# Moving five of eight shared-expert groups behind the routed experts, with the final gathers and rows between them

## The edit

Three shared groups (12 tiles) run before the experts and five (20 tiles) after them. The routing steps are spread over the VectorE work of the first three groups; the scatters read rows that are loaded into a ring of 8 tiles of their own. The whole sorted array is zeroed by 16 transfers during the convolution in place of the spare-row scatters. There are 79 expert tiles. All weights are packed into one array before the launch, so that a half of the shared expert's weights has the form of one expert's; they are loaded and split as experts 0 and 1 of a further round after expert 15. In the last five groups, gathers, additions, statistics, normalisation and stores of tiles are placed between the steps of the groups. The barriers around the experts are gone. Shared weights are split by ScalarE and VectorE in the first round.

```diff
+    NX = NT * TOPK + E - 1
+    NXT = NX + 1
...
+    BEFORE = 3
+    AFTER = GROUPS - BEFORE
+    EARLY = BEFORE * GT
+    PER = -(-EARLY // (AFTER - 1))
+    assert PER <= SC
+    def early_tile(k, j):
+        i = (k - 1) * PER + j
+        return i if j < PER and k < AFTER and i < EARLY else None
+    def late_tile(k, j):
+        return (BEFORE + k - 1) * GT + j
+    gathered, judged, finished = [], [], []
+    for k in range(1, AFTER + 1):
+        for j in range(SC):
+            gathered += [late_tile(k, j)] + ([early_tile(k, j)] if early_tile(k, j) is not None else [])
...
+    finished += [late_tile(AFTER, j) for j in range(GT)]
...
+        OR = 8
...
+        o_g = o_scope.enter_context(nc.sbuf_tensor("o_g", [P, OR, TOPK, D], F32))
+        o_y = o_scope.enter_context(nc.sbuf_tensor("o_y", [P, OR, D], F32))
...
+        e_ws = sbm("e_ws", [P, WR * 2 * WS], F32R)
...
+        e_y = m_x[:, 0]
+        e_h = m_h[:, :, 0:F]
+        e_hTh, e_hTl = m_hTh[:, 0:2, 0:F], m_hTl[:, 0:2, 0:F]
...
+                    for n in range(2):
+                        sp.dma_start(e_w[:, n], weights[n]).then_inc(m_win, 16)
...
+            def clear_sorted(h, u, r):
+                if u % 2 == 0:
+                    if isinstance(h, int) and h == 0:
+                        sp.wait_ge(s_zero, 1)
+                    sp.dma_start(xg[bass.ds(h * (ZT * P // 2), ZT * P)].rearrange("(n p) d -> p n d", p=P),
+                                 zeros[:].unsqueeze(1).to_broadcast([P, ZT, D])).then_inc(s_fill, 16)
...
+            def load_group(g):
+                sp.dma_start(m_x[:, g % 2], group_rows(x2r, g)).then_inc(m_xs[g % 2], 16)
+            def store_group(g):
                 sp.wait_ge(m_ad, (g + 1) * GT)
-                sp.dma_start(group_rows(x2s, g), m_x[:, u]).then_inc(m_sto[u], 16)
...
+                sp.dma_start(group_rows(x2s, g), m_x[:, g % 2]).then_inc(m_sto[g % 2], 16)
+            def stage(t):
+                if t >= AR:
+                    sp.wait_ge(r_sc[t % AR], t // AR * 16 * TOPK)
+                sp.dma_start(o_b[:, t % AR], x2r[t * P:(t + 1) * P]).then_inc(x_in[t % AR], 16)
+            for g in range(2):
+                load_group(g)
+            for t in range(AR):
+                stage(t)
+            for g in range(2, BEFORE):
+                store_group(g - 2)
+                sp.wait_ge(m_sto[g % 2], g // 2 * 16)
+                load_group(g)
+                for t in range(AR * (g - 1), min(AR * g, NT)):
+                    stage(t)
+            for t in range(AR * (BEFORE - 1), NT):
+                stage(t)
+            store_group(BEFORE - 2)
+            for u in range(AR):
+                sp.wait_ge(r_sc[u], NT // AR * 16 * TOPK)
             for t in range(XR):
                 sp.dma_start(e_x[:, t], xg[t * P:(t + 1) * P]).then_inc(e_xin[t], 16)
-            for u in range(2):
-                store_group(GROUPS - 2 + u, u, GROUPS // 2 - 1)
-            after_shared(sp)
+            store_group(BEFORE - 1)
...
+            def load_bases(t, u, r):
+                if isinstance(t, int) and t == 0:
+                    for g in range(BEFORE - 2, BEFORE):
+                        sp.wait_ge(m_sto[g % 2], (g // 2 + 1) * 16)
+                    for i in range(OR):
+                        load_base(i)
+                    if BEFORE % 2:
+                        load_group(BEFORE)
+            pipelined(sp, NX, XR, [(load_sorted, 0), (store_sorted, 5), (load_bases, 6)])
             for u in range(XR):
-                sp.wait_ge(e_sto[u], 16 * NX // XR)
-            after_experts(sp)
-            with sp.Fori(1, NT // OR) as i:
-                for u in range(OR):
-                    load_base(i * OR + u, u, i)
+                sp.wait_ge(e_sto[u], 16 * len(range(u, NX, XR)))
+            for g in range(BEFORE + BEFORE % 2, BEFORE + 2):
+                load_group(g)
+            for n, t in enumerate(finished):
+                sp.wait_ge(o_ym, n + 1)
+                sp.dma_start(rows_of_head(out.rearrange("b n d -> (b n) d"), t), o_y[:, n % OR]
+                             ).then_inc(o_sto[n % OR], 16)
+                if t + OR < EARLY:
+                    load_base(t + OR)
+                if t >= EARLY and t % GT == GT - 1 and t // GT + 2 < GROUPS:
+                    load_group(t // GT + 2)
+            for u in range(OR):
+                sp.wait_ge(o_sto[u], 16 * NT // OR)
...
+            def down_and_next(g, at, following):
+                for j in range(GT):
+                    if following:
+                        if j == 0:
+                            tile_T(g + 1, 0)
+                        if j < GT - 1:
+                            tile_T(g + 1, j + 1)
...
+            for g in range(BEFORE):
                 for j in range(SC):
+                    if g == 0 and j == SC - 1:
+                        counts()
+                    up_gate(g, j, LOADED_FIRST)
...
+                down_and_next(g, LOADED_FIRST, g + 1 < BEFORE)
...
+            for j in range(GT):
+                tile_T(BEFORE, j)
+            pe.wait_ge(e_yc, NX)
+            pe.wait_ge(e_wld, E + 2)
+            for g in range(BEFORE, GROUPS):
+                for j in range(SC):
+                    up_gate(g, j, LOADED_LAST)
+                down_and_next(g, LOADED_LAST, g + 1 < GROUPS)
...
+            def normalise_out(t):
+                n, p = finished.index(t), judged.index(t)
+                src = m_x[:, t // GT % 2, t % GT] if t >= EARLY else o_b[:, t % OR]
+                act.wait_ge(l_nm, NSEG + NT + p + 1)
+                wait(act, o_sto[n % OR], n // OR * 16)
+                nc.scalar.activation(o_y[:, n % OR], src, ACT.Identity, bias=n_nb[:, p:p + 1],
+                                     scale=n_rstd[:, p:p + 1]).then_inc(o_ym, 1)
+            group_high(BEFORE)
+            act.wait_ge(e_hT, NX)
+            act.wait_ge(e_yp, NX)
+            for k in range(1, AFTER + 1):
+                for j in range(SC):
+                    silu(BEFORE + k - 1, j)
+                    if k > 1:
+                        normalise_out(late_tile(k - 1, j))
+                    if j and early_tile(k, j - 1) is not None:
+                        normalise_out(early_tile(k, j - 1))
+                if early_tile(k, SC - 1) is not None:
+                    normalise_out(early_tile(k, SC - 1))
+                if k < AFTER:
+                    group_high(BEFORE + k)
+            for j in range(GT):
+                normalise_out(late_tile(AFTER, j))
...
+            def token_slots(k, o3):
+                step(V.tensor_tensor(lb3, pos3, o3, ALU.mult))
+                step(V.tensor_reduce(r_s0[:], lb3, AX.X, ALU.add))
+                V.tensor_copy(r_slot[:, k], r_s0[:]).then_inc(r_sl, 1)
+                dve.wait_ge(r_sl, k + 1)
...
+            logits_shifted()
+            shared_low(0)
+            shared_low(1)
+            for j in range(GT):
+                tile_low(0, j)
+            logits_biased()
+            shared_low(2)
+            for g in range(BEFORE):
                 for j in range(SC):
...
+                    if g == 0 and j == 0:
+                        choice(o13, None)
+                    if g == 0 and j == 1:
+                        choice(o23, o13)
+                    if g == 0 and j == 2:
+                        both_choices()
+                    if g == 0 and j == 3:
+                        expert_sizes()
+                    hidden(g, j)
+                    if g == 1 and j < 2:
+                        tile_experts((2 * j, 2 * j + 1))
+                    if g == 1 and j == 2:
+                        tile_tables()
+                    if g == 1 and j == 3:
+                        first_expert_low()
+                    if g == 2 and j == 0:
+                        probabilities()
+                    if g == 2 and j == 1:
+                        chosen_shares()
+                for j in range(GT):
+                    if g == 0 and j == 0:
+                        expert_starts()
+                    if g + 1 < BEFORE:
+                        if j == 0:
+                            tile_low(g + 1, 0)
+                        if j < GT - 1:
+                            tile_low(g + 1, j + 1)
+                    add_shared(g, j)
+                    if g == 0 and j == 0:
+                        token_slots(0, o13)
+                    if g == 0 and j == 1:
+                        token_slots(1, o23)
...
+            def combine(tiles):
+                rows = [m_x[:, t // GT % 2, t % GT] if t >= EARLY else o_b[:, t % OR] for t in tiles]
+                for t, x in zip(tiles, rows):
+                    q = gathered.index(t)
+                    if t < EARLY:
+                        dve.wait_ge(x_in[t % OR], BASE_IN + (t // OR + 1) * 16)
+                    dve.wait_ge(o_in[q % OR], (q // OR + 1) * 16 * TOPK)
+                    nc.vector.scalar_tensor_tensor(x, o_g[:, q % OR, 0], r_w[:, 0, t:t + 1], x, ALU.mult, ALU.add
```

(211 more changed lines are left out.)

467 lines of the change are left out of this document (198 added, 269 removed).

## What the kernel has to compute

```python
def _L0_ffn_ref(x, router_w, router_bias, Wu, Wg, Wd, Su, Sg, Sd):
    flat = x.reshape(Bx * Tx, D)
    logits = flat @ router_w.T
    scores = jax.nn.softmax(logits, axis=-1)
    _, topk_idx = jax.lax.top_k(logits + router_bias, TOPK)
    ...
    for e in range(N_EXPERTS):
        h = jax.nn.silu(flat @ Wu[e]) * (flat @ Wg[e])
        out = out + combine[:, e:e + 1] * (h @ Wd[e])
    for s in range(N_SHARED):
        out = out + jax.nn.silu(flat @ Su[s]) * (flat @ Sg[s]) @ Sd[s]
    return out.reshape(Bx, Tx, D)
x = _layernorm(x + _L0_attn_ref(x), axis=-1)
x = _layernorm(x + _L0_xattn_ref(ctx_2048, ctx_2048, x, L0_xattn_ssm_kernel, L0_xattn_D, 8), axis=-1)
x = _layernorm(x + _L0_ffn_ref(x, ...), axis=-1)
```

## Baseline

| | |
|---|---|
| median, 3 runs | 1402.92 us |
| profiled execution, time / span | 1403.17 / 1401.6 us |
| TensorE (PE) busy | 1163.0 us, 83% |
| VectorE (DVE) busy | 718.8 us, 51% |
| GpSimd (POOL) busy | 815.9 us, 58% |
| ScalarE (ACT) busy | 456.9 us, 33% |
| PE busy, 540 to 560 us | 2.48 us |
| PE busy, 900 to 1260 us | 359.03 us |
| PE busy, 1280 to 1402 us | 0.00 us |
| POOL, DVE, ACT busy, 1280 to 1402 us | 71.76, 65.96, 25.15 us |

### One profiled run, no edit

How to read it: one execution, slowest core, us unless ns; L and a number is a source line. 1 busy time by engine, 2 the same in 40 slices (tenths; PEclk the granted TensorE clock), 3 DMA queues, 4 the chain that set the end, 5 groups by cost and what they waited for, 6 DMA issues and landing times.

```text
span 1401.6 us, 27000 instructions
## 1 busy us (share of the span) xinstructions
PE 1163.0 (83%) x8520; PEld 1021.9 (73%) x8521; DVE 718.8 (51%) x2054; ACT 456.9 (33%) x776; POOL 815.9 (58%) x591
## 2 busy tenths in 40 slices
PE   6866999999989993899999997699999999991000
PEld 5656899999989993688888875588887888881000
DVE  5873777767767776733333335632322323223662
ACT  3874234324424423122222211133333333330222
POOL 5899888878877834256222346555597561005870
PEclk9997999999999996899999998799999999996555
DMA  8895444444444302146333344444655443326883
GB/s 281 280 296 145 110 112 107 117 114 103 117 118 102 100 24 83 53 197 231 120 120 120 136 179 165 135 150 158 202 195 191 157 155 112 105 92 209 293 306 119
DMA packets 98017, 213.95 MB, mean 153 GB/s; under 512 B 11312, under 2 KB 11312, under 8 KB 97952
## 3 DMA queue, kind: packets, MB, share of 16 engines
q1 hardware_dynamic: 75168, 141.86, 33.6%
q0 software_dynamic: 18432, 62.93, 12.8%
q10 hardware_dynamic: 4352, 8.39, 1.8%
HBM read 137.47 MB, written 75.66 MB: 152 GB/s over the span
## 4 chain that ended last, share of the span: by engine, by line
PE 72%; DVE 10%; POOL 6%; DMA 6%; issue 3%; ACT 1%; ACTq 0%; SPq 0%; DVEq 0%; POOLq 0%
PE ps L683 23%; PE ps L569 17%; PE ps L635 11%; PE ps L650 6%; PE ps L583 5%; DMA out<-o_y 4%; POOL o_g L1341 2%; PE ps L673 2%; PE ps L556 2%; PE ps L527 2%; POOL a_diag L1197 2%; PE ps L665 1%; PE ps L621 1%; POOL a_x L1204 1%; DMA a_xT<-in_x_segments_columns 1%
## 5 line engine op out<-in xcount | busy, mean ns | idle before, releaser
L683 PE MATMUL ps<-e_ws,e_xTh 128*128 x640 | 212.0, 413 | 21.6 <-DVE e_h L1139 10.8
L569 PE MATMUL ps<-c_kvh,c_gh 128*128 128x256 f32 (+1 forms) x640 | 201.8, 315 | 10.6 <-DVE c_za L947 10.4
L1244 POOL TENSOR_TENSOR c_kvl<-c_kv,c_kvh 128x2304 fp32r<-128x2304 f32 x32 | 165.4, 5168 | 72.6 <-ACT c_kvh L750 71.3
L569 PE MATMUL ps<-c_kvh,c_gl 128*128 128x256 f32 (+1 forms) x640 | 190.8, 298 | 0.0
L569 PE MATMUL ps<-c_kvl,c_gh 128*128 128x256 f32 (+1 forms) x640 | 190.7, 298 | 0.0
L1275 POOL DMA_INDIRECT sorted_rows<-m_x,r_slot x64 | 65.8, 1029 | 156.1 <-DMA m_x<-x_rows 113.5
L1305 POOL TENSOR_TENSOR e_ws<-e_w,one 128x3072 fp32r<-128x3072 f32 x16 | 84.9, 5308 | 119.2 <-PE ps L683 89.5
L683 PEld LDWEIGHTS ps<-e_ws,e_xTh 128*128 128x128 f32 x640 | 117.1, 193 | 44.6 <-issue 23.2
L1341 POOL DMA_INDIRECT o_g<-sorted_results,r_slot x64 | 66.3, 1037 | 127.8 <-SPq L330 109.2
L569 PEld LDWEIGHTS ps<-c_kvh,c_gh 128*128 128x128 f32 x640 | 122.6, 192 | 12.9 <-DVE c_za L947 7.5
L928 DVE TENSOR_TENSOR c_zb<-ps,c_qT 128x160 f32<-128x160 f32 (+2 forms) x384 | 70.4, 239 | 115.0 <-PE ps L569 89.7
(11 more groups left out here) (185 smaller groups left out, 2598.8 us busy)
## 6 DMA issues: line engine op xcount, KB each, us to landing
e_x<-sorted_rows SPq DMA_DIRECT2D x80, 256.0 KB, 2.7
sorted_results<-e_y SPq DMA_DIRECT2D x80, 256.0 KB, 2.0
c_kT<-in_ctx SPq DMA_DIRECT2D x32, 384.0 KB, 6.3
a_xT<-in_x_segments_columns SPq DMA_DIRECT2D x32, 256.0 KB, 4.3
a_x<-in_x_segments SPq DMA_DIRECT2D x32, 256.0 KB
x_reversed<-a_x SPq DMA_DIRECT2D x64, 128.0 KB, 3.4
c_gh<-kernel_reversed_high SPq DMA_DIRECT2D x32, 256.0 KB, 4.1
c_gl<-kernel_reversed_low SPq DMA_DIRECT2D x32, 256.0 KB, 5.4
```

Of the source, the lines that this page charges most:

```text
L569: last = nc.tensor.matmul(acc, a[:, u % 4, g], b[:, u % 2, m, lo:hi], start=(n == 0), stop=(n == 3 * (NC - c) - 1))
L683: last = nc.tensor.matmul(bank, a[:, c * P:(c + 1) * P], b, start=(n == 0), stop=(n == 3 * rows - 1))
L1244: nc.gpsimd.tensor_tensor(c_kvl[:, u % 2], c_kv[:, u % 2], c_kvh[:, u % 2].bitcast(F32), ALU.subtract).then_inc(c_kvld, 1)
```

## On the chip

New time over old: 0.9555, so faster.

The changed kernel takes 1340.2 us (median of 4 runs, 1337.63 to 1344.31) against 1403.24 us before: a ratio of 0.9555, with a 95% interval of 0.9536 to 0.9573. That is 63 us faster, where 138 us were forecast; the time lies above the range.

The account below looks back on a forecast made before the run. TensorE was taken to bound the feed-forward part except at its ends. Experts from about 684 take 378 us, to about 1064; five groups add 175 (1240), VectorE 15, the end 10: 1265 us, range 1240 to 1295.

Parts of the forecast that it names:

- The stages before the experts: Before the experts: three shared groups end near 660, sorted rows ready near 676, TensorE waits some 15 us, expert matmuls from about 684.
- The first shared matmul: Start of the first shared group: near 553 us instead of 570, no longer behind the choice of experts on VectorE.
- 64 scatters: Before the experts: slots known at about 590, then scatters at 1.03 us plus 0.3 us of issue take 83 us.
- The expert tiles: Expert stage on TensorE: 79 tiles at 4.78 us take 378 us, from about 684 to about 1064.
- The last stage: After the experts: five shared groups add 175 us, with 15 for VectorE and 10 for the last tiles' final work.
- a tight VectorE: Late groups: VectorE needs 6 us or more a step against TensorE's 5.4; 3 us a group allowed, 15 in all.
- fit below 175: Late groups: 83 us of gathers on GpSimd fit under the five groups' 175 us.
- The end: End of the kernel: the last four tiles' statistics, normalisation and stores add 10 us.
- The strongest case against a gain: In-order queues interlock, 134 us back, scatters wait for the third group, some 70 more: about 1470 us; chance of slower 0.015.

## Review

### Why the prediction was right in direction and short by 75 us

**The main cause.** The kernel became 63 us faster mainly because the gathers, additions, normalisations and stores of the final rows, 134 us without a matmul before, now run beside the matmuls of five shared groups. With the rows of the last three groups loaded early in both, the kernel took 1311.7 us with that work between the groups' steps and 1396.2 us with it behind them; the kernel before took 1402.5 us in the runs beside them. So without the overlap the whole rest of the change is worth 6 us. In the changed kernel itself the overlap brought 50 us (the tail and five groups took 259 us in place of 309), and the stages before it the rest: 35 us gained up to the experts' steady pace, 20.5 lost in the expert tiles.

**The stages before the experts: right.** The first shared matmul was forecast near 553 us and came at 551.3; it no longer waits for the choice of experts on VectorE. The scatters were forecast to end the stage before the experts, with the sorted rows ready near 676 and matmuls from 684: the last scatter ended at 672.3, landed at 675.4, and the first expert matmuls ran at 684.65. TensorE waited 17.8 us for the rows, where some 15 were forecast. The chain before them is 64 scatters from 589.5 us on, 83 us as forecast; that it fitted so closely is partly luck, as the forecast's own terms, 1.03 and 0.3 us each, make 85.

**The expert tiles: the sum missed a stall.** The 79 tiles were given 378 us, which from 684 ends at 1062, where the prediction wrote 1064 (its terms add up to 1262 us in all, not 1265). They took 393 us and ended at 1077.9, that is 4.98 us a tile in place of 4.78. TensorE stood for 7.9 us, to 719.8 us, waiting for sorted rows that took 9.7 us to land; they were issued behind eight loads of base rows (the rows with the shared result that the final additions start from) and a 1 MB load, and beside two loads of 1.5 MB of expert weights. With these nine loads moved to a later tile the kernel took 1336.3 us instead of 1340.2, a difference that the spread of the two hardly shows. TensorE then did not wait at the old place, though the weights were loaded there as before, and waited 5.8 us at the new one, to 875.7 us: the burst cost about the same at both places. The Trainium skill, page "DMA: Bandwidth & Descriptors", section "Issuing engines are not separate DMA queues", says that transfers started by different engines share the same 16 DMA engines and interleave; the trace agrees, with the share of those engines at 0.99 from 703 to 720 us. The rest of the 15 us is mostly TensorE's restart at the lower clock. From 684 to 740 us its 211 matmuls kept it busy for 46.7 us; at the pace of 740 to 1078 us (338 us for 1683) they would take an estimated 42.4. The granted clock was 0.80 of full from 680 to 700 us and 0.88 from 700 to 720, a mixture of its two levels of 1.2 and 2.4 GHz, after it had been busy for only 3.7 of the 20 us before.

**The last stage: the step that failed.** The prediction gave it 175 us for five groups, 15 for a tight VectorE and 10 for the end, 200 in all. It took 259, which is 59 of the missing 75 us. The step that failed is the overlap: it argued that 83 us of gathers on GpSimd "fit below 175", which is true of the amount and says nothing of the order, and it put the loads of the groups' rows at nothing. Two waits were left out, of about equal size:

- The rows of the third to fifth of the five groups behind the experts (the late groups) can be loaded only into a buffer whose last tile is normalised. The 1 MB load was issued at 1163.8, 1218.0 and 1269.7 us and took 7.2 to 10.0 us, with TensorE waiting up to 16.9 us each time and 46.4 in all. With the rows loaded early into the idle weight buffer, the kernel took 1311.7 us: 28.5 less than the changed kernel's 1340.2.
- The pair of scales that a tile is normalised with is computed on GpSimd. It stood behind four gathers of 1.3 us in GpSimd's queue, ScalarE's normalisation behind the scale, the next silu behind the normalisation. Without the gathers and additions the kernel took 1308.6 us, 31.6 less; with both left out of the way, 1273.4 us and 35.8 us a group. With early rows and only the order of scales and gathers turned, it took 1294.1 us, so 17.6 us were order alone. The traces place the remaining 20.7 us against the kernel without gathers: about 10 us at the start, where 16 gathers (20 us) come before the first scale, 6 and 4 us in the next two groups, where the chain still runs through GpSimd's gathers, and 1 us in the fourth, where VectorE is the slowest.

About 10 of the 59 us are not waits but slower matmuls after them. From 1078 us to the end TensorE was busy for 184.8 us at a granted clock of 0.85, between its levels of 1.2 and 2.4 GHz; the same five groups took 174.5 us at 1.00 when the final work stood behind them and TensorE hardly waited.

The Trainium skill, page "PSUM — Partial Sum Buffer", section "Engine vs sequencer instructions", says that the queues of ScalarE, VectorE and GpSimd are strict FIFO. The trace agrees: in the kernel with early rows alone, the scales ran at 1205.16 us right behind four gathers and 7 us after the scales before them.

**VectorE: right mechanism, wrong weight.** The prediction allowed 3 us a group because a step (a quarter of a group) has more VectorE work than TensorE's 5.4 us. Once loads and order were out of the way, a step of the fourth late group took 5.78 us against TensorE's 5.44, so the excess is 0.34 us, about 1 us over three steps. The 15 us were allowed for VectorE, where they were hardly needed, and nothing for GpSimd's order and the row loads.

**The end: right.** 10 us were allowed after the last matmuls; these ended at 1326.0 and the span at 1336.9.

**The strongest case against a gain did not happen.** It was that the in-order queues interlock until nothing of the final work is hidden (134 us back). They do interlock, but with the row loads and the gathers and additions out of the way the kernel took 66.8 us less, so the interlocks cost up to about that, and the overlap still brought 50 us. Nor did the scatters wait for the third group: they began at 589.5 us, beside it.

### What to carry to other kernels

When work is moved under an engine with time to spare, adding up busy times shows only that it could fit. Follow each in-order queue through one step: what stands ahead of the short instruction that others wait for (here scales of 0.6 to 0.9 us behind 5.2 us of gathers), and when the buffer for the group after next comes free. Put short, awaited instructions ahead of long ones that nobody waits for yet, and look for a buffer that is idle in this stage before accepting a load behind the last reader. Moving the burst of nine transfers here moved its stall (7.9 us of waiting became 5.8 at the new place) and did not remove it.

### What the runs showed of the hardware that was not expected

VectorE's routing shares became far cheaper by moving alone. In the kernel before they ran beside GpSimd's splitting of weights (5.3 and 6.8 us an instruction), and an addition and a multiply of 128x32 took 5.3 and 6.3 us; in the changed kernel the same two, beside scatters, took 0.19 us each. The costliest groups before the change, 853 to 896 us, and VectorE's timeline after it:

```profile
L1307 POOL TENSOR_TENSOR e_ws<-e_w,e_ws 128x3072 fp32r<-128x3072 f32 x3 | 20.4, 6808 | 0.2
L1305 POOL TENSOR_TENSOR e_ws<-e_w,one 128x3072 fp32r<-128x3072 f32 x3 | 15.9, 5315 | 24.2 <-SPq L330 24.1
...
L1127 DVE TENSOR_TENSOR r_w<-r_u 128x32 f32<-128x32 f32 x1 | 6.3, 6309 | 0.0
L1125 DVE TENSOR_TENSOR r_u<-r_u 128x32 f32<-128x32 f32 x1 | 5.3, 5341 | 0.0
```

```profile
646.51 0.19 DVE L1189 TENSOR_TENSOR r_s<-r_s 128x32 f32<-128x32 f32 x1
...
647.12 0.19 DVE L1191 TENSOR_TENSOR r_w<-r_s 128x32 f32<-128x32 f32 x1
```

Both slow ones began within 0.4 us of one of GpSimd's instructions and ended within 0.1 us of its end (886.5 and 893.2 us). A reduction to 128x32 and a reciprocal of 128x32, which read one input, took 0.68 and 0.35 us beside such a GpSimd instruction at 860 to 862 us and the same beside the scatters. The Trainium skill, page "GPSIMD Engine Reference", section "Specifications", lists GpSimd's SBUF interfaces as shared with VectorE, with contention for VectorE instructions that take two SBUF inputs; these rows agree. No run separated this from other causes.
